# Two graph layers on one core: preparing each stage's entry ahead of the border, storing per tile, and an attention loop without spare matmuls

## The diff under test

- Each of the three stages gets its entry from the stage before it. `turn_early` transposes tiles 0 to 2 of `xn`, `turn_late` the other two; ScalarE and VectorE split them into parts. `first_product(half, f)` makes the next stage's first product for one half of the columns and one of two feature blocks; three of its four quarters stand ahead of the border, the fourth behind it. The first weights are split ahead of the border as well. PSUM banks and the parts' tiles are shared by all stages.
- The heads' transposes of `proj` and of the biases move into the end of layer 0's experts; those of layer 1's expert biases move into the convolutions.
- The last expert's output goes to one PSUM bank per tile, is added per tile, and in the last stage is stored per tile. The block that stored all of it is gone.
- The attention's loop loses its four spare matmuls per tile; the last tile's sums go to a bank of their own, so that its aggregation no longer waits for the tile before it. The eight spare matmuls at each stage's end become five or none.
- The whole (unsplit) transposed features, which GpSimd added up from the parts, are copied by ScalarE.

```diff
+def turn_early(pe, nc, g, entry):
+    pe.wait_ge(entry.xn, EARLY)
+    for k in range(KB):
+        for t in range(EARLY):
+            mm = nc.tensor.transpose(g.fm[k][:, 1, t * R:(t + 1) * R], g.xn[:, t, k * P:(k + 1) * P], g.ident[0:R, 0:R])
+    mm.then_inc(entry.turned, 1)
+def turn_late(pe, nc, g, entry, t):
+    pe.wait_ge(entry.xn, t + 1)
+    for k in range(KB):
+        mm = nc.tensor.transpose(g.rt[t - EARLY][:, k * R:(k + 1) * R], g.xn[:, t, k * P:(k + 1) * P], g.ident[0:R, 0:R])
+    mm.then_inc(entry.turned, 1)
+def first_product(pe, nc, g, entry, half, f):
+    at = slice(half * CH, (half + 1) * CH)
+    tiles = 1 if half == 0 else T - EARLY + 1
+    if half:
+        pe.wait_ge(entry.low, 1)
+        if entry.needs_whole:
+            pe.wait_ge(entry.whole, 1)
+    pe.wait_ge(entry.high, tiles)
+    pe.wait_ge(entry.w_hi, 1)
+    mm = product(pe, nc, [(g.fm[f][:, half, 0:CH], at)], KB, lambda i, k: g.w_parts[i][:, 0, k, f * P:(f + 1) * P], lambda j, k: g.xT_parts[j][:, k],
+                 left_low=(entry.w_lo, 1), right_low=(entry.low, tiles))
+    if half:
+        mm.then_inc(entry.fm_done, 1)
...
# attention, TensorE
                 if t:
                     pe.wait_ge(edges_turned, t)
-                    for _ in range(SPARE):
-                        nc.tensor.matmul(aux[1][0:R, BANK - P:BANK], g.ones[0:R, 0:R], g.ones[0:R, :], start=True, stop=True)
...
+            pe.wait_ge(used, GH * T)
+            turn_early(pe, nc, g, entry)
             aggregate(T - 1)
-            pe.wait_ge(edges_turned, T)
-            spare_matmuls(nc, g, aux[2])
+            turn_late(pe, nc, g, entry, T - 2)
+            pe.wait_ge(zeros, 6)
+            for f in range(KB):
+                first_product(pe, nc, g, entry, 0, f)
+            pe.wait_ge(agg_made, T - 1)
+            turn_late(pe, nc, g, entry, T - 1)
+            first_product(pe, nc, g, entry, 1, 0)
...
# experts, SyncE
+            if top2:
+                for t in range(T):
+                    sp.wait_ge(rt_free, (E + 1) * BANKS + t + 1)
+                    sp.dma_start(rows(out)[:, t], g.x1[:, t]).then_inc(stored, 16)
+                sp.wait_ge(stored, 16 * T)
...
# end of layer 0's experts, TensorE
+            if top2:
+                spare_matmuls(nc, g, aux, 5)
-            last_layer(E - 1, 1, BANKS)
+            last_layer(E - 1, 1, last=True)
             if not top2:
-                spare_matmuls(nc, g, aux)
...
+                spare_matmuls(nc, g, aux, 5)
+                pe.wait_ge(g.hb_ready, 1)
+                turn_early(pe, nc, g, after)
+                first_product(pe, nc, g, after, 0, 0)
+                pe.wait_ge(rt_free, (E + 1) * BANKS + T)
+                turn_late(pe, nc, g, after, T - 2)
+                first_product(pe, nc, g, after, 0, 1)
+                turn_late(pe, nc, g, after, T - 1)
+                first_product(pe, nc, g, after, 1, 0)
...
# end of the convolutions, TensorE
-            spare_matmuls(nc, g, aux)
-def store(nc, g, out):
...
-            sp.dma_start(rows(out), g.x1[:]).then_inc(stored, 16)
-            sp.wait_ge(stored, 16)
+            spare_matmuls(nc, g, aux, 5)
+            for u in (H3 + HB - 2, H3 + HB - 1):
+                pe.wait_ge(fm_free[u % 2], u // 2 + 1)
+            turn_early(pe, nc, g, entry)
+            first_product(pe, nc, g, entry, 0, 0)
+            turn_late(pe, nc, g, entry, T - 2)
+            first_product(pe, nc, g, entry, 0, 1)
+            turn_late(pe, nc, g, entry, T - 1)
+            first_product(pe, nc, g, entry, 1, 0)
```

More of the change, by code:

```diff
@@ new lines, in first_weights_high @@
+def first_weights_high(act, nc, g, entry, whole):
+    for m in range(3):
+        nc.scalar.copy(g.w_parts[0][:, m], whole[m][:]).then_inc(entry.w_hi, 1)
+def turn_early(pe, nc, g, entry):
[9 more added lines that the diff above has]
+    mm.then_inc(entry.turned, 1)
@@ new lines, in late_columns, with split_early_high, split_late_high @@
+def late_columns(g, x, t):
+    return x[:, :, t * R:(t + 1) * R], g.rt[t - EARLY][:, 0:KB * R].rearrange("p (k n) -> p k n", k=KB)
+def split_early_high(act, nc, g, entry):
+    act.wait_ge(entry.turned, 1)
+    for k in range(KB):
+        ins = nc.scalar.copy(g.xT_parts[0][:, k, 0:EARLY * R], g.fm[k][:, 1, 0:EARLY * R])
+    ins.then_inc(entry.high, 1)
+def split_late_high(act, nc, g, entry, t):
+    act.wait_ge(entry.turned, t - EARLY + 2)
+    to, src = late_columns(g, g.xT_parts[0], t)
+    nc.scalar.copy(to, src).then_inc(entry.high, 1)
@@ new lines, in whole_early, with whole_late, split_early_low @@
+def whole_early(act, nc, g, entry):
+    act.wait_ge(entry.low, 1)
+    for k in range(KB):
+        ins = nc.scalar.copy(g.xT[:, k, 0:EARLY * R], g.fm[k][:, 1, 0:EARLY * R])
+    ins.then_inc(entry.whole, 1)
+def whole_late(act, nc, g, entry, t):
+    act.wait_ge(entry.low, t - EARLY + 2)
+    to, src = late_columns(g, g.xT, t)
+    nc.scalar.copy(to, src).then_inc(entry.whole, 1)
+def split_early_low(dve, nc, g, entry):
+    dve.wait_ge(entry.high, 1)
+    for k in range(KB):
+        at = (slice(None), k, slice(0, EARLY * R))
+        ins = nc.vector.tensor_tensor(g.xT_parts[1][at], g.fm[k][:, 1, 0:EARLY * R], g.xT_parts[0][at].bitcast(F32), ALU.subtract)
+    ins.then_inc(entry.low, 1)
@@ L244, in count_mix_and_attend @@
         agg = dst_space[:, 4 * N:4 * N + 2 * D].rearrange("p (b h o) -> p b h o", b=2, h=GH)
-        cnt = [a.ps(f"cnt{t}", [P, BANK]) for t in range(T)]
-        aux = [a.ps(f"aux{i}", [P, BANK]) for i in range(3)]
+        cnt = [g.fm[0][:, 0], g.fm[0][:, 1], g.fm[1][:, 0], g.fm[1][:, 1], g.rt[0][:]]
+        aux = [g.rt[1][:], g.rt[2][:], g.aux[:]]
         x_in, edges_in, gat_in, mix_in = (a.sem(n) for n in ("x_in", "edges_in", "gat_in", "mix_in"))
@@ L305, in _ @@
             nc.gpsimd.memset(g.h[:, :, :, GO:GO + 1], 1.0).then_inc(zeros, 1)
+            for part in range(2):
+                nc.gpsimd.memset(g.xT_parts[part][:, :, N:NF].bitcast(F32), 0.0).then_inc(zeros, 1)
             own.add(nc.gpsimd.memset(g.minus_half[:], -0.5))
@@ L515, in _ @@
             weigh(T - 1)
+            for t in range(1, EARLY):
+                standard(t)
             finish(T - 2)
[L517 to L520, removed]
+            split_early_low(dve, nc, g, entry)
+            standard(T - 2)
+            first_weight_low(dve, nc, g, entry, g.first_w[0])
             dve.wait_ge(edges_mm, T)
             nc.vector.tensor_reduce(g.deg[:], aux[1][0:R, DEG:DEG + T * T].rearrange("p (t s) -> p s t", t=T), AX.X, ALU.add)
+            finish(T - 1)
+            split_late_low(dve, nc, g, entry, T - 2)
+            standard(T - 1)
+            split_late_low(dve, nc, g, entry, T - 1)
         @block.scalar
@@ L637, in _ @@
                         levels(t + 2)
+            act.wait_ge(g.first_w_in, 48)
+            first_weights_high(act, nc, g, entry, g.first_w)
+            split_early_high(act, nc, g, entry)
+            whole_early(act, nc, g, entry)
+            for t in range(EARLY, T):
+                split_late_high(act, nc, g, entry, t)
+            for t in range(EARLY, T):
+                whole_late(act, nc, g, entry, t)
         @block.tensor
@@ L772, in __init__ @@
         self.xT = a.sb("xT", [P, KB, NF])
-        self.edges = a.sb("edges", [R, T, NF])
+        self.xT_parts = a.parts("xT", [P, KB, NF])
+        self.w_parts = a.parts("w", [P, 3, KB, D])
+        self.fm = [a.ps(f"fm{i}", [P, 2, BANK]) for i in range(2)]
+        self.rt = [a.ps(f"rt{i}", [P, BANK]) for i in range(3)]
+        self.aux = a.ps("aux", [P, BANK])
+        self.all_edges = a.sb("edges", [P, T, NF])
+        self.edges = self.all_edges[0:R]
         self.deg = a.sb("deg", [R, T])
@@ L782, in __init__ @@
         self.var_ready, self.rstd_ready = a.sem("var_ready"), a.sem("rstd_ready")
+class Entry:
+    def __init__(self, a, whole):
+        self.xn, self.turned, self.high, self.low, self.whole, self.w_hi, self.w_lo, self.fm_done = (
+            a.sem(n) for n in ("xn", "turned", "high", "low", "whole", "w_hi", "w_lo", "fm_done"))
+        self.needs_whole = whole
 def share_attention(g, a):
@@ L840, in share_layer1, with spare_matmuls, run_experts @@
     g.att = a.sb("att", [R, T, D])
-def spare_matmuls(nc, g, bank):
-    for _ in range(SPARE_END):
+def spare_matmuls(nc, g, bank, n):
+    for _ in range(n):
         nc.tensor.matmul(bank[:, 0:P], g.ones[:], g.ones[:], start=True, stop=True)
-def run_experts(nc, inp, g, layer):
+def run_experts(nc, inp, g, layer, out=None):
     pre = f"L{layer}_ffn_"
@@ L861, in run_experts @@
         raw = [g.first_w, [a.sb(f"raw1_{m}", [P, KB, D]) for m in range(3)]]
-        w = [[a.parts(f"w{s}_{m}", [P, KB, D]) for m in range(3)] for s in range(2)]
+        w = [[[x[:, m] for x in g.w_parts] for m in range(3)], [a.parts(f"w1_{m}", [P, KB, D]) for m in range(3)]]
         hid = [a.sb(f"hid{m}", [P, KB, NF]) for m in range(2)]
         hid_parts = [a.parts(f"hid{m}", [P, KB, NF]) for m in range(2)]
```

(162 more changed lines are left out.)

159 lines of the change are left out of this document (62 added, 97 removed).

## The program it belongs to

```python
xn = layernorm(x)
x = x + gat(xn, src, dst) + linear_attention(xn)         # 4 graph heads, 8 mixing heads
x = x + sum_e softmax_gate_e * mlp_e(layernorm(x))       # 8 experts of 3 layers, all used
xn = layernorm(x)
x = x + gcn(xn, src, dst) + performer_block(xn)          # 3 convolutions; 8 heads of 256
x = x + top2_gates(layernorm(x))-weighted sum of mlp_e   # 6 experts, gates of the best two
```

## Where the time went without the edit

| | before |
|---|---|
| median of 3 runs | 729.99 us (727.29 to 730.35) |
| the profiled execution's own time | 733.21 us |
| its span | 731.5 us |
| mean granted TensorE clock | 0.956 of full speed |
| TensorE busy (matmul) | 680.5 us, 93% |
| VectorE busy | 471.3 us, 64% |
| ScalarE busy | 375.1 us, 51% |
| GpSimd busy | 239.6 us, 33% |

### Profiler output for the unedited kernel

One profiled execution on the slowest core, in us unless ns is written; L12 is line 12 of the kernel. 1 busy time (PEld: TensorE's weight loads), 2 busy tenths in 40 slices (PEclk: granted clock), 3 DMA queues, 4 the chain that ended last, 5 costly groups with the idle time before them and its releaser, 6 DMA issues. The chain is left out here.

```text
span 731.5 us, 13045 instructions
## 1 busy us (share of the span) xinstructions
PE 680.5 (93%) x4789; PEld 657.2 (90%) x4789; DVE 471.3 (64%) x971; ACT 375.1 (51%) x633; POOL 239.6 (33%) x220
## 2 busy tenths in 40 slices
PE   5999999799899999789999999999789999979995
PEld 5999999699899999789999999999789788978994
DVE  7999998998275565646456456556725533647663
ACT  6977776862255654356546546546313231335451
POOL 1031030011443330584364364364423021164420
PEclk9999999898599999799999999999989999989999
DMA  4000001000352200121021021010034200032101
GB/s 131 18 1 1 2 1 70 0 2 1 96 152 72 72 0 1 42 71 37 29 65 36 29 65 36 29 36 0 1 101 127 88 1 1 1 95 75 57 0 36
DMA packets 31975, 30.66 MB, mean 42 GB/s; under 512 B 5021, under 2 KB 29780, under 8 KB 31935
## 3 DMA queue, kind: packets, MB, share of 16 engines
q1 hardware_dynamic: 31935, 30.13, 14.0%
HBM read 29.47 MB, written 0.65 MB: 41 GB/s over the span
## 5 line engine op out<-in xcount | busy, mean ns | idle before, releaser
L645 PE MATMUL count_cnt<-count_src_space,count_dst_space 125*125 125x313 bf16 x800 | 112.3, 302 | 8.2 <-DVE count_src_space L363 6.4
L645 PEld LDWEIGHTS count_cnt<-count_src_space,count_dst_space 125*125 125x125 bf16 x800 | 109.0, 139 | 10.5 <-DVE count_src_space L363 7.1
L109 DVE TENSOR_TENSOR ffn_hid_lo<-ffn_hid,ffn_hid_hi 128x628 fp32r<-128x628 f32 x56 | 52.1, 934 | 63.3 <-ACT ffn_hid L1109 63.2
L360 DVE TENSOR_SCALAR count_dst_space<-count_node_no,count_dst_f 125x626 bf16<-125x626 f16 x160 | 54.6, 385 | 0.1
L109 POOL TENSOR_TENSOR heads_w_lo<-first_head_raw,heads_w_hi 128x512 fp32r<-128x512 f32 x32 | 45.7, 1441 | 15.2 <-ACT heads_w_hi L1478 15.1
L109 POOL TENSOR_TENSOR heads_kT_lo<-heads_kT,heads_kT_hi 128x628 fp32r<-128x628 f32 x16 | 24.7, 1542 | 67.7 <-ACT heads_kT L1499 67.7
L1109 ACT ACTIVATE ffn_hid_hi<-ffn_fm,g_affine 128x628 fp32r<-128x628 f32 x32 | 28.0, 875 | 33.3 <-PE ffn_fm L1177 31.7
L109 POOL TENSOR_TENSOR ffn_w_lo<-ffn_raw,ffn_w_hi 128x512 fp32r<-128x512 f32 x21 | 28.6, 1372 | 40.9 <-DVE ffn_w_hi L971 40.9
L542 ACT ACTIVATE count_src_space<-count_away,count_field,count_neg_field 125x314 bf16<-125x314 f16 x75 | 42.0, 638 | 0.0
L172 POOL TENSOR_SCALAR g_rstd<-g_mv 125x1 f32<-125x1 f32 x15 | 4.4, 290 | 113.8 <-DVE g_mv L165 113.7
L109 POOL TENSOR_TENSOR ffn_w_lo<-first_w,ffn_w_hi 128x512 fp32r<-128x512 f32 x21 | 27.8, 1331 | 37.3 <-DVE ffn_w_hi L971 36.0
(11 more groups left out here) (400 smaller groups left out, 1938.8 us busy)
## 6 DMA issues: line engine op xcount, KB each, us to landing
first_w<-in_L_ffn_expert_w SPq DMA_DIRECT2D x9, 256.0 KB, 4.4
ffn_raw<-in_L_ffn_expert_w SPq DMA_DIRECT2D x9, 256.0 KB, 2.8
first_w<-in_L_ffn_W SPq DMA_DIRECT2D x8, 256.0 KB, 4.7
ffn_raw<-in_L_ffn_W SPq DMA_DIRECT2D x8, 256.0 KB, 2.8
first_head_raw<-in_L_mix_Wk SPq DMA_DIRECT2D x8, 256.0 KB
first_head_raw<-in_L_mix_Wq SPq DMA_DIRECT2D x8, 256.0 KB
first_head_raw<-in_L_mix_Wv SPq DMA_DIRECT2D x8, 256.0 KB
first_head_raw<-in_L_mix_Wo SPq DMA_DIRECT2D x8, 256.0 KB, 3.3
```

Source lines behind the costliest of these rows:

```text
L109: return engine.tensor_tensor(lo[at], whole[at], hi[at].bitcast(F32), ALU.subtract)
L360: ins = nc.vector.tensor_scalar(hot_dst[:, i, :], node_no[:], dst_f[:, c:c + 1], None, ALU.is_equal)
L645: mm = nc.tensor.matmul(cnt[t][0:R, 0:LO], hot_dst[:, i, t * R:(t + 1) * R], hot_src[:, i, 0:LO], start=first, stop=last)
```

## Timing with the edit

The kernel now needs 2.2% more time.

The changed kernel takes 744.40 us (median of 4 runs, 743.47 to 746.60) against 728.85 us before: a ratio of 1.0218, 95% interval 1.0183 to 1.0253. The profiled executions span 742.6 us and 731.5 us, and the mean granted clock is 0.948 where it was 0.956.

A forecast was written before the change was run, and what follows sets the result against it. The prediction took a chain of dependent steps, not an engine's work, to limit the borders, and VectorE the loop next. Gains of 3.5, 5.5, 3.5, 3 and 1 us sum to 16.5; less 1.5 gives 715 us, range 706 to 725.

The forecast's parts named there:

- 3.5 us at the border into layer 1's experts: Border into layer 1's experts: with transposes and three quarters of the first product done before it, 3.5 us off.
- The borders: Entries into layer 0's experts, heads and layer 1's experts: first products end sooner, 3.5, 5.5 and 3.5 us off.
- The forecast's only term for this: Splits that now compete with the additions on VectorE and ScalarE: 1.5 us taken off the summed gain.
- The loop: Attention's loop: 1.09 us of TensorE per tile goes, but VectorE limits next, so 1 us gained in all.
- the strongest other side: Attention's loop without spare matmuls: clock falls, tiles grow, 28 us eat the gain, about 742 us; chance of slower 0.10.
- The store: End of the kernel: the store per tile begins about 3 us sooner with a shorter tail, 3 us off.

## Review

### Why the prediction was wrong

The prediction was 715 us with a range of 706 to 725; the kernel took 744.4 us.

**Main cause.** The change moved the transposes of layer 1's expert biases into the first convolution. Their two loads of 6 KB are issued there only at 547.92, behind a 1 MB weight and six broadcast vectors. TensorE waits 11.6 us for them and then works at the lower of its two clock levels, 1.2 GHz (granted 0.50 from 556.2 to 560; the next products take 0.63 us where they took 0.40). With nothing changed but these loads issued first, the kernel takes 730.8 us, ratio 1.0021 (0.9994 to 1.0049) to the one before: 13.6 of the 15.6 us of loss are this one wait and what follows it. The step that failed: the forecast counted work that leaves a border as pure gain, 3.5 us at the border into layer 1's experts, and put at nothing what the moved work would wait for in the stage that received it. The changed kernel's code showed the loads' new place, behind eleven other issues.

**The borders.** Forecast gains: 3.5, 5.5 and 3.5 us. Each is measured from the work just ahead of the border to the end of the first product. From the end of the last aggregation into layer 0's experts that takes 13.3 us before and 9.1 us after, 4.2 us less. From the start of the last expert's last layer into the heads it takes 20.9 and 14.7 us, 6.3 us less. From the start of the convolutions' last product into layer 1's experts it takes 21.0 and 18.8 us, 2.3 us less. (One profiled execution each; with the bias loads issued first the three are the same within 0.1 us.) So the mechanism of these three terms held, and their sum too, 12.7 us against 12.5.

A gain that the forecast left out lies just ahead of the first border. The last tile's sums now have a bank of their own, and from the end of the aggregation before it to its own end the last tile takes 5.0 us instead of 9.6. Before, it begins after a wait and runs at the lower clock (granted 0.50 from 179.1 to 187.5; 1.00 from 180.2 to 184.5 after), which the kernel before and, below it, the kernel after show:

```profile
179.11 8.66 PE L752 MATMUL count_aux<-early_h,count_src_space 125*125 125x65 f32 x40 [0.93 <-DVE count_dst_space L487]
```
```profile
180.19 4.48 PE L866 MATMUL g_aux<-early_h,count_src_space 125*125 125x65 f32 x40
```

Whether the clock before is low there in every execution, one trace does not show.

What failed second is the step from "the first product ends sooner" to "the kernel ends sooner". With the bias loads issued first, the lead on the kernel before shrinks behind the three first products from 10.1 to 4.1, from 11.1 to 2.8 and from 7.8 to 0.6 us (about 3 us of the second come back by the first convolution). The forecast's only term for this was 1.5 us, for splits that compete with additions on VectorE and ScalarE; loads that still start at the border were put at nothing, so this term was far too small. The stages started with work and loads of their own that had been hidden behind the slow entry. In the heads TensorE waits 7.4 us for VectorE, whose opening copies and additions take 11.8 us in this kernel where they took 4.2 before; with the additions moved behind head 0's sums of squares the wait goes and 6.2 us return at the next need of VectorE, for 1.8 us of time, not clear of noise. In layer 1's experts it waits 5.0 us for the router's small loads, still issued behind the border, and then makes the router's product at the lower clock, 4.56 us instead of 2.28; with these loads ahead of the border as well the kernel takes 727.9 us, 2.9 us less.

**The loop.** Forecast: 1 us gained, since VectorE would limit the loop; and as the strongest other side, a clock that falls in it, for 742 us in all. The clock did fall, from 0.95 to 0.83 over the loop in the profiled executions, but the tiles did not grow by 28 us. The last but one aggregation ends at 178.19 before and 1.5 us later in the kernel after; in the three other kernels without the spare matmuls (bias loads issued first, alone or with the router's loads or the heads' additions moved) it ends 0.9 to 1.3 us sooner than before, which agrees with the forecast of 1 us. In time it does not show: with the four spare matmuls put back, beside the bias loads issued first, the kernel takes 730.3 us against 730.8 us without them. So the 742 us of that rival lie next to the measured time by luck.

**The store.** Forecast: 3 us. From the start of the last expert's last layer to the end of the span it is 11.9 us before and 9.3 us with stores per tile, 2.6 us gained; the first store is issued 1.5 us behind that start instead of 4.7. This term held.

**What stays open.** At the first border 6 us of lead are lost between the first product and the second layer: a wait for a load of 1.1 to 1.8 us, and the gate's product, now ahead of the second layer, at the lower clock (4.37 us instead of 2.25). No run separated these. With the bias loads issued first the median is 1.2 us above the kernel before, while its trace ends 2.6 us sooner than that of the kernel before; the long profiled execution of the latter would make up for it, but where in it the extra time lies is not known. No kernel was run with all the edits together.

### What to carry to other kernels

When work moves ahead into an earlier stage, its loads move too: find the line in that stage's queue at which they are issued, count what stands in front, and set it against the time at which the engine arrives. A stage whose entry gets shorter meets the next thing that was hidden by the long entry, a load that starts at the border or another engine's own opening work; read from the trace when each of those is ready, and book as gain only the time up to the latest of them. A small load that is needed early belongs at the head of the queue.

### What the hardware showed that was not expected

An issue is not always cheap for the engine that makes it. In the changed kernel's convolutions SyncE's issues take about 0.4 us each for the first loads (535.51 to 537.12), and 1.0 to 2.2 us each for the broadcast vectors behind the large weight, so six of them held up the next issue by 9 us (538.80 to 547.92). With the bias loads issued first the same six took 0.4 to 3.1 us each, and 1.2 to 2.3 us before; why, no run shows.

VectorE's additions became slower beside GpSimd. The same line, a sum of two 125x256 operands, in the kernel before, while GpSimd has nothing to do (302.4 to 308.2), and in the kernel after, while GpSimd splits queries and weights (its rows in the last fence):

```profile
306.57 1.42 DVE L1389 TENSOR_TENSOR layer_att<-g_xn,first_head_bo 125x256 f32<-125x256 f32 x4
```
```profile
305.73 1.73 DVE L1541 TENSOR_TENSOR layer_att<-g_xn,first_head_bo 125x256 f32<-125x256 f32 x1
307.39 0.41 DVE L1541 TENSOR_TENSOR layer_att<-g_xn,first_head_bo 125x256 f32<-125x256 f32 x1
309.38 1.48 DVE L1541 TENSOR_TENSOR layer_att<-g_xn,first_head_bo 125x256 f32<-125x256 f32 x1
```
```profile
305.62 1.56 POOL L109 TENSOR_TENSOR heads_qT_lo<-heads_qT,heads_qT_hi 128x628 fp32r<-128x628 f32 x1
307.65 1.52 POOL L109 TENSOR_TENSOR heads_qT_lo<-heads_qT,heads_qT_hi 128x628 fp32r<-128x628 f32 x1 [0.47 <-ACT heads_qT L1638]
309.13 2.84 POOL L109 TENSOR_TENSOR heads_w_lo<-first_head_raw,heads_w_hi 128x512 fp32r<-128x512 f32 x2
```

Before, each addition takes about 0.4 us; after, four of the five take 1.5 to 1.7 us. The Trainium skill, SBUF — State Buffer, section on who interferes with whom, says that a VectorE instruction with two inputs in SBUF contends with a GpSimd instruction that reads SBUF, and that the loser is blocked for the other's whole instruction. The trace agrees: each of the four slow additions begins while a GpSimd subtraction runs and ends about 0.3 us after it (the one that begins at 305.73 ends at 307.46, the subtraction at 307.18), and the one that begins in GpSimd's gap, at 307.39, takes 0.41 us. No run here changed GpSimd's work alone, and ScalarE had more to do there too, so this is read from the traces and not tested.
